# Attention stage of a macaron layer: one ring of six PSUM banks instead of pools of four and two, and new step lists for its first turns

## The diff under test

The four score banks and the two other banks become one ring of six, used by scores and all other PE results in the order of the list, and the places of many steps in the repeated turn move by a few hundredths. Turns -2, -1 and 0 are replaced by three lists: FIRST_INPUT (batch 0's preparation), FIRST_SCORES (batch 0's maxima, batch 1's preparation, and the probabilities of batch 0's first two quads of heads) and SECOND_SCORES (the other two quads, with batch 1's maxima and batch 2's preparation). For batch 0, tiles 0 and 1 are rotated and split on DVE, tiles 2 and 3 on POOL as before; the odd half of x is added on DVE; a `pow` on POOL is issued once ahead of the data; and batch 0's operands are stacked part by part, as each part is ready. The split of batch 0's maxima (NEG 0) stands ahead of batch 1's first rotation on POOL.

```diff
--- before.py
+++ after.py
@@ -694,7 +694,7 @@
 HP = 32
 PAGE = 64
 SCALE = HD ** -0.5
-SCORE_BANKS, MISC_BANKS, OUT_BANKS = 4, 2, 2
+RING_BANKS, OUT_BANKS = 6, 2
 
 
 
@@ -724,18 +724,18 @@
 
 
 Q_TILES, K_TILES = (0, 2), (1, 3)
-PROJECT = [(0.07, ("XT", 0)), (0.11, ("XT", 1)), (0.15, ("LAT", 0)), (0.19, ("Q", 0)), (0.21, ("SWAP", 0)),
-           (0.24, ("K", 0)), (0.27, ("SWAP", 1)), (0.32, ("HIGH", 0)), (0.36, ("Q", 1)), (0.38, ("HIGH", 1)),
-           (0.41, ("SPLIT", 0)), (0.44, ("SPLIT", 1)), (0.44, ("K", 1)), (0.45, ("SWAP", 2)), (0.50, ("SWAP", 3)),
-           (0.60, ("HIGH", 2)), (0.68, ("HIGH", 3)), (0.73, ("SPLIT", 2)), (0.76, ("SPLIT", 3))]
-NEXT_INPUT = [(0.47, ("SUM",)), (0.62, ("STATS", 0)), (0.66, ("STATS", 1)), (0.70, ("STATS", 2)), (0.77, ("STATS", 3)),
-              (0.86, ("NORM",))]
-VALUES = [(0.02, ("V", 0)), (0.05, ("V", 1))]
-TAIL = [(0.09, ("OUT", QUADS - 1)), (0.29, ("AT", 0)), (0.33, ("AT", 1)), (0.40, ("WO", 0)), (0.53, ("WO", 1))]
+PROJECT = [(0.03, ("XT", 0)), (0.055, ("XT", 1)), (0.09, ("LAT", 0)), (0.13, ("Q", 0)), (0.16, ("SWAP", 0)),
+           (0.18, ("K", 0)), (0.22, ("SWAP", 1)), (0.29, ("HIGH", 0)), (0.33, ("Q", 1)), (0.365, ("HIGH", 1)),
+           (0.39, ("SPLIT", 0)), (0.40, ("K", 1)), (0.415, ("SPLIT", 1)), (0.44, ("SWAP", 2)), (0.51, ("SWAP", 3)),
+           (0.61, ("HIGH", 2)), (0.69, ("HIGH", 3)), (0.74, ("SPLIT", 2)), (0.765, ("SPLIT", 3))]
+NEXT_INPUT = [(0.43, ("SUM",)), (0.57, ("STATS", 0)), (0.61, ("STATS", 1)), (0.65, ("STATS", 2)), (0.785, ("STATS", 3)),
+              (0.87, ("NORM",))]
+VALUES = [(0.02, ("V", 0)), (0.07, ("V", 1))]
+TAIL = [(0.11, ("OUT", QUADS - 1)), (0.25, ("AT", 0)), (0.30, ("AT", 1)), (0.44, ("WO", 0)), (0.53, ("WO", 1))]
 ALL_MAXIMA = quads_maxima(range(QUADS))
 MAXIMA = ([((n + 0.5) / len(ALL_MAXIMA), step) for n, step in enumerate(ALL_MAXIMA)]
-          + [(0.58, ("NEG", 0)), (0.72, ("MAX", 0))])
-LATE_MAXIMA = [(0.02, ("NEG", 1)), (0.13, ("MAX", 1))]
+          + [(0.58, ("NEG", 0)), (0.75, ("MAX", 0))])
+LATE_MAXIMA = [(0.02, ("NEG", 1)), (0.15, ("MAX", 1))]
 
 
 def quads_probs(first, last):
@@ -778,12 +778,55 @@
     return out
 
 
-STACKS = [("STACK", 0), ("STACK", 1)]
 ENTERING = PROJECT + NEXT_INPUT
 FULL_TURN = with_stacks(place(OUTPUTS, VALUES + TAIL + ENTERING + MAXIMA + LATE_MAXIMA))
-TURNS = ([(-2, steps_of(ENTERING) + STACKS),
-          (-1, place(steps_of(MAXIMA), VALUES + ENTERING) + STACKS),
-          (0, with_stacks(place(OUTPUTS, VALUES + ENTERING + MAXIMA + LATE_MAXIMA)))]
+
+
+def of_batch(b, steps):
+    return [(b, step) for step in steps]
+
+
+def at_places(b, placed):
+    return [(at, (b, step)) for at, step in placed]
+
+
+def from_to(first, last, steps):
+
+    return [(first + (last - first) * n / len(steps), step) for n, step in enumerate(steps)]
+
+
+FIRST_INPUT = of_batch(-2, [("XT", 0), ("XT", 1), ("Q", 0), ("LAT", 0), ("SWAP", 0), ("K", 0), ("SWAP", 1),
+                            ("Q", 1), ("K", 1), ("SWAP", 2), ("HIGH", 0), ("HIGH", 1), ("SPLIT", 0), ("SPLIT", 1),
+                            ("STACK", 0), ("SWAP", 3), ("SUM",), ("STATS", 0), ("STATS", 1), ("STATS", 2), ("STATS", 3),
+                            ("NORM",)])
+FIRST_SCORES = steps_of(
+    from_to(0.0, 0.36, of_batch(-1, quads_maxima(range(2))))
+    + from_to(0.36, 0.72, of_batch(-1, quads_maxima(range(2, QUADS))))
+    + from_to(0.58, 1.0, of_batch(0, quads_probs(0, 2)))
+    + at_places(-2, [(0.032, ("HIGH", 2)), (0.052, ("HIGH", 3)), (0.082, ("SPLIT", 2)), (0.112, ("SPLIT", 3)),
+                     (0.113, ("STACK", 1))])
+    + at_places(0, [(0.74, ("NEG", 1)), (0.82, ("MAX", 1))])
+    + at_places(-1, [(0.01, ("V", 0)), (0.03, ("V", 1)), (0.05, ("XT", 0)), (0.08, ("XT", 1)), (0.11, ("LAT", 0)),
+                     (0.15, ("Q", 0)), (0.365, ("NEG", 0)), (0.37, ("SWAP", 0)), (0.20, ("K", 0)), (0.38, ("SWAP", 1)),
+                     (0.42, ("HIGH", 0)), (0.33, ("Q", 1)), (0.39, ("K", 1)), (0.40, ("MAX", 0)), (0.46, ("HIGH", 1)),
+                     (0.49, ("SPLIT", 0)), (0.53, ("SPLIT", 1)), (0.54, ("SWAP", 2)), (0.56, ("STACK", 0)),
+                     (0.62, ("SWAP", 3)), (0.68, ("HIGH", 2)), (0.78, ("SUM",)), (0.80, ("HIGH", 3)),
+                     (0.84, ("SPLIT", 2)), (0.88, ("SPLIT", 3)), (0.89, ("STACK", 1)), (0.90, ("STATS", 0)),
+                     (0.91, ("STATS", 1)), (0.92, ("STATS", 2)), (0.93, ("STATS", 3)), (0.95, ("NORM",))]))
+
+
+def with_stack(half, steps):
+
+    out = list(steps)
+    at = max(out.index(("S2", 2 * half + 1, "C", GROUP_BANKS["C"] - 1)), out.index(("SPLIT", K_TILES[half])))
+    return out[:at + 1] + [("STACK", half)] + out[at + 1:]
+
+
+SECOND_SCORES = place(quads_probs(2, QUADS), VALUES + ENTERING + MAXIMA + [(0.06, ("OUT", 1))])
+SECOND_SCORES = with_stack(1, SECOND_SCORES)
+SECOND_SCORES.insert(SECOND_SCORES.index(("SPLIT", K_TILES[0])) + 1, ("STACK", 0))
+TURNS = ([(b, [step]) for b, step in FIRST_INPUT + FIRST_SCORES]
+         + [(0, SECOND_SCORES)]
          + [(b, FULL_TURN) for b in range(1, B - 3)]
          + [(B - 3, with_stacks(place(OUTPUTS, VALUES + TAIL + PROJECT + MAXIMA + LATE_MAXIMA))),
             (B - 2, place(OUTPUTS, VALUES + TAIL + MAXIMA + LATE_MAXIMA)),
@@ -902,9 +945,9 @@
         smax_rest = [sb(f"smax_rest{n}", [P, NT, H // 2]) for n in range(2)]
         smaxT = [sb(f"smaxT{n}", [TOP * H // 2, T], BF16) for n in range(2)]
 
-        p_score = [ps(f"p_score{n}", [P, T]) for n in range(SCORE_BANKS)]
+        p_ring = [ps(f"p_ring{n}", [P, T]) for n in range(RING_BANKS)]
         p_out = [ps(f"p_out{n}", [P, T]) for n in range(OUT_BANKS)]
-        p_misc = [ps(f"p_misc{n}", [P, T]) for n in range(MISC_BANKS)]
+        p_score = p_misc = p_ring
 
         pairs_ready = sem("pairs_ready")
         x_loaded, x_summed, x_stored = sem("x_loaded"), sem("x_summed"), sem("x_stored")
@@ -913,10 +956,10 @@
         rope_ready, high_ready, rest_ready = sem("rope_ready"), sem("high_ready"), sem("rest_ready")
         middle_ready, low_ready = sem("middle_ready"), sem("low_ready")
         stack_loaded = [sem(f"stack_loaded{half}") for half in range(2)]
-        misc_ready = [sem(f"misc_ready{n}") for n in range(MISC_BANKS)]
-        misc_free = [sem(f"misc_free{n}") for n in range(MISC_BANKS)]
-        score_ready = [sem(f"score_ready{n}") for n in range(SCORE_BANKS)]
-        score_free = [sem(f"score_free{n}") for n in range(SCORE_BANKS)]
+        bank_ready = [sem(f"bank_ready{n}") for n in range(RING_BANKS)]
+        bank_free = [sem(f"bank_free{n}") for n in range(RING_BANKS)]
+        misc_ready = score_ready = bank_ready
+        misc_free = score_free = bank_free
         smax_parts_ready = sem("smax_parts_ready")
         smax_loaded = [sem(f"smax_loaded{e}") for e in range(2)]
         quad_done, outT_ready = sem("quad_done"), sem("outT_ready")
@@ -932,7 +975,7 @@
 
         def turns(eng, turn):
 
-            misc, scores = Rotation(MISC_BANKS), Rotation(SCORE_BANKS)
+            misc = scores = Rotation(RING_BANKS)
             for b, steps in TURNS:
                 turn(b, b % 2, steps, misc, scores)
 
@@ -960,26 +1003,41 @@
                             sp.dma_start(to[u][s:SR:len(slots), heads, :],
                                          parts[r][:, part, :]).then_inc(stack_loaded[half], 16)
 
+                last_scores = {}
+
+                def stack_by_parts(half, u):
+
+                    heads = slice(half * H // 2, (half + 1) * H // 2)
+                    for ready, which in ((high_ready, HIGH), (middle_ready, MIDDLE), (low_ready, LOW)):
+                        for r, to, slots in ((Q_TILES[half], qs, Q_SLOTS), (K_TILES[half], ks, K_SLOTS)):
+                            sp.wait_ge(ready, r + 1)
+                            for s, part in enumerate(slots):
+                                if part == which:
+                                    sp.dma_start(to[u][s:SR:len(slots), heads, :],
+                                                 parts[r][:, part, :]).then_inc(stack_loaded[half], 16)
+
                 def turn(b, u, steps, misc, scores):
                     n, j = b + 1, b + 2
-                    last_scores = {}
                     for step in steps:
                         if step[0] in MISC_STEPS:
                             m, used = misc.next()
                         if step[0] in ("S1", "S2"):
                             place = scores.next()
                             if step[0] == "S2":
-                                last_scores[step[1] // 2] = place
-                        if step == ("XT", 1) and ("STATS", 0) in steps:
+                                last_scores[b, step[1] // 2] = place
+                        if step == ("XT", 1) and j + 1 < B:
                             sp.wait_ge(misc_free[m], used + 1)
                             load_x(j + 1)
                         if step[0] == "SUM":
                             store_x(j + 1)
                         if step[0] == "STACK":
```

(62 more changed lines are left out.)

## What the kernel has to compute

```python
x = x + 0.5 * _L0_ffn_ref(_layernorm(x), ...)
x = x + _L0_attn_ref(_layernorm(x), wq, w_down, wk_up, wv_up, wo)
x = x + 0.5 * _L0_ffn_ref(_layernorm(x), ...)

# attention, per batch
q = (x @ wq).reshape(B, T, H, D)
lat = x @ w_down
k = (lat @ wk_up).reshape(B, T, H, D)
v = (lat @ wv_up).reshape(B, T, H, D)
q, k = _apply_rope(q, cos, sin), _apply_rope(k, cos, sin)
scores = jnp.einsum('bqhd,bkhd->bhqk', q, k) * scale
allowed = pages[None, :] <= pages[:, None]          # pages of 64 tokens
scores = jnp.where(allowed, scores, finfo.min)
attn = softmax(scores)
out = jnp.einsum('bhqk,bkhd->bqhd', attn, v).reshape(B, T, E)
return out @ wo
```

## The kernel as it stood

| | |
|---|---|
| time, median of 3 (range) | 2141.75 us (2141.07 to 2145.09) |
| profiled execution: time / span | 2149.97 us / 2147.8 us |
| busy, share of the span | PE 85%, DVE 58%, ACT 50%, POOL 41% |
| PE busy, 575 to 630 us (batch 0 prepared) | 12.12 us of 55 |
| PE busy, 630 to 683 us | 30.08 us of 53 |
| PE busy, 683 to 734 us | 44.96 us of 51 |
| PE busy, 800 to 1400 us (turns all alike) | about 92 to 94 us of each 100 |
| mean granted clock of the profiled execution | 0.939 |

### One profiled run, no edit

One profiled execution on the slowest core, in us unless ns is written; L12 is line 12 of the kernel. 1 busy time (PEld: TensorE's weight loads), 2 busy tenths in 40 slices (PEclk: granted clock), 3 DMA queues, 4 the chain that ended last, 5 costly groups with the idle time before them and its releaser, 6 DMA issues. The chain is left out here.

```text
span 2147.8 us, 33771 instructions
## 1 busy us (share of the span) xinstructions
PE 1815.0 (85%) x11330; PEld 1148.6 (53%) x11330; DVE 1245.0 (58%) x3068; ACT 1075.9 (50%) x2132; POOL 881.5 (41%) x948
## 2 busy tenths in 40 slices
PE   5999997999445899999999999996999998877673
PEld 3665665887322444444444444443566655766662
DVE  4878885434225666666666666671778876322221
ACT  4676762111023777677676667764767765000000
POOL 1101102788555566656665555500011100545554
PEclk9999998999766999999999999998999999889987
DMA  2344435999533333334444434312223431767763
GB/s 79 125 146 131 129 126 146 263 261 263 108 108 89 90 109 110 109 110 117 117 119 117 117 108 121 89 51 81 76 81 110 126 116 55 187 171 173 184 160 42
DMA packets 218232, 269.71 MB, mean 126 GB/s; under 512 B 18378, under 2 KB 185322, under 8 KB 218094
## 3 DMA queue, kind: packets, MB, share of 16 engines
q1 hardware_dynamic: 193518, 230.20, 35.6%
q0 software_dynamic: 24576, 37.77, 9.4%
HBM read 136.17 MB, written 80.25 MB: 101 GB/s over the span
## 5 line engine op out<-in xcount | busy, mean ns | idle before, releaser
L1185 DVE TENSOR_REDUCE a_smax<-a_p_score 128x1 f32<-128x512 f32 (+2 forms) x768 | 352.8, 506 | 140.7 <-PE a_p_score L1255 134.0
L1094 ACT ACTIVATE a_probs<-a_p_score 128x512 f32<-128x512 f32 x640 | 366.3, 610 | 99.2 <-PE a_p_score L1267 97.4
L1255 PE MATMUL a_p_score<-p_ks,p_qs 100*128 100x512 bf16 (+3 forms) x1024 | 252.5, 310 | 43.3 <-DMA p_ks<-a_parts 33.4
L611 ACT ACTIVATE e_silu<-e_p_up 88x256 f32<-88x256 f32 x128 | 48.5, 379 | 470.2 <-PE e_p_up L653 470.2
L653 PE MATMUL e_p_up<-e_xT,h_w 128*88 128x128 f32 x2048 | 269.9, 290 | 0.0
L1267 PE MATMUL a_p_score<-p_qs,p_ks 103*128 103x512 bf16 (+3 forms) x1024 | 248.1, 306 | 12.0 <-ACT a_probs L1094 11.3
L653 PEld LDWEIGHTS e_p_up<-e_xT,h_w 128*88 128x88 f32 x2048 | 253.9, 170 | 0.2
L47 POOL TENSOR_TENSOR f_rstd<-f_mv,eps 128x4 f32<-128x4 f32 x32 | 25.6, 800 | 550.9 <-DVE f_mv L41 546.4
L455 PE MATMUL f_p_up<-f_xnT,f_ws1T 128*128 128x512 f32 x384 | 187.4, 611 | 1.5 <-ACT f_xnT L250 1.5
L625 DVE TENSOR_TENSOR e_hidden<-e_silu,e_p_up 88x256 f32<-88x256 f32 x128 | 53.4, 417 | 230.2 <-ACT e_silu L611 230.2
L575 POOL DMA_INDIRECT e_got<-rows,slot_token x128 | 126.1, 985 | 145.5 <-issue 133.2
(11 more groups left out here) (135 smaller groups left out, 3226.6 us busy)
## 6 DMA issues: line engine op xcount, KB each, us to landing
h_w<-w_in SPq DMA_DIRECT2D x128, 352.0 KB
p_qs<-a_parts SPq DMA_DIRECT2D x192, 128.0 KB, 2.4
p_ks<-a_parts SPq DMA_DIRECT2D x192, 128.0 KB, 2.4
h_w<-w_in SPq DMA_DIRECT2D x128, 176.0 KB
rows<-f_row SPq DMA_DIRECT2D x32, 640.0 KB, 7.0
h_x<-x_in SPq DMA_DIRECT2D x16, 512.0 KB, 5.9
acc<-h_x SPq DMA_DIRECT2D x16, 512.0 KB, 2.8
acc<-blank SPq DMA_DIRECT2D x16, 512.0 KB, 4.1
```

The lines of the kernel that those rows point to most:

```text
L1094: nc.scalar.activation(to[:], p_score[s][:], ACT.Exp, scale=SCALE).then_inc(score_free[s], 1)
L1185: ins = nc.vector.tensor_reduce(smax[:, t, 4 * g + h:4 * g + h + 1], p_score[s][:, at:at + length], AX.X, ALU.max)
L1255: ins = nc.tensor.matmul(p_score[s][:, at:at + length], qs[1 - u][0:SR + MASK, 4 * g + h, t * P:(t + 1) * P], ks[1 - u][0:SR + MASK, 4 * g ...
```

## Measured

Faster: a run takes 2.9% less time than it did.

The changed kernel takes 2085.24 us (median of 4 runs, 2078.74 to 2088.00), the kernel before on the same chips 2143.42 us (median of 4 runs). The ratio is 0.9713, with a 95% interval of 0.9669 to 0.9758: 58 us, or 2.9%, faster. The profiled execution has a span of 2081.1 us against 2147.8.

The account below looks back on a forecast made before the run. The prediction took PE as the attention's fullest engine, starved in its first turns. It summed 21 us (first score), 13 us (packing) and 10 us (repeated turns) to 44 us, all on the path: 2098 us, range 2078 to 2124.

Parts of the forecast that it names:

- The step on the first score: First turns: a shortened first chain starts batch 0's first score at about 609 us, 21 us earlier.
- The step on packing: The 104 us after the first score: PE's 75 us of work packed at 85 to 90% fullness, 13 us less.
- The step on the repeated turn: Repeated turns: MAX 1 moved back by 0.02 and the ring taking some bank waits, about 10 us over twelve turns.
- The way to a slower kernel: Shared ring: late bank readers delay scores 1.5 us per quarter of 14 turns, 84 us; about 2180 us; slower 0.04.

## Afterwards

### Why the time came out in the range, though by other terms than forecast

**The outcome.** The forecast was 2098 us (2078 to 2124) and faster; measured were 2085.24 us, 2.9% under the 2143.42 us of before. The direction and the range held; the sum behind them did not. It gave the first turns 34 us and the repeated turns 10. By the output addition that marks each turn in the timelines, the first turns gained 16.1 us and the twelve repeated turns 37.4. One term was 18 us too large and the other 27 us too small, and that they nearly cancelled, so that the time fell in the range, is luck.

**The main cause.** The repeated turn fell from 51.2 us to 48.6 us, by two things of about equal weight. First, the wait of 2.99 us at MAX 0, in every turn, was taken away: there PE transposes the row maxima, and it stood until POOL had split them. The kernel before with nothing moved but MAX 0 (0.72 to 0.75) and the sum of the next input (0.47 to 0.43) lost this wait entirely, had turns of 49.8 us and ran in 0.9873 of the time of before (0.9815 to 0.9931). Second, with that wait gone, PE ran into the banks, and there the ring pays: with four and two banks in the changed kernel a turn took 49.9 us and the kernel 2107.04 us (0.9792 of before), with a ring of five 49.4 us and 2090.90 us (0.9782), with six 48.6 us and 2085.24 us (0.9713). The order matters. With the new first turns and the old places of the repeated turn, a turn took 52.3 us with the ring and 52.4 us without it (medians), and PE waited 3.8 us for POOL in each with the ring and 3.1 us without: my reading is that with the ring PE only came to MAX 0 sooner. The granted clock was 0.95 to 0.98 in both.

Over the whole attention, from its start to its last output addition, the traces add up so: 903.7 us before, 878.9 us with the two places moved, 867.2 us with all of the change but the ring, 847.7 us with all of it. That is 24.8, 11.7 and 19.5 us, 56 in sum. Of the 11.7 us, 10.6 stand in the first turns; of the ring's 19.5 us, 14.9 are in the twelve repeated turns, 3.6 in the first turns and 1.0 in the last. The Trainium skill (Perfetto Trace Analysis, Optimizing Tensor Performance, Matmuls) says that independent groups of matmuls should rotate through different PSUM banks, so that the reading of one overlaps with the next. This case agrees, with a limit beside it: one rotation over six banks in place of rotations over four and two gave 1.3 us a repeated turn, but only once the wait for POOL was gone.

**The step on the first score was right.** It was put at about 609 us, 21 us earlier, from the early `pow`, the addition on DVE, the stacking ahead of the next sum and a first half that does not share POOL. It started at 609.27 us, 20.4 us earlier. The first two were given about 5 us: from the start of the addition to the end of POOL's scales for batch 0 it took 9.9 us before and 5.1 us after. The second engine weighs little: with batch 0 rotated on POOL alone, the first score came only 3.8 us later and turn 1's addition 1.8 us later, counted from the start, and the kernel took 2084.29 us. The rest of the gain belongs to the order, and the stacking by parts that no longer waits for the next input; these were not taken apart.

**The step on packing failed.** It took another 13 us from filling PE in the next 100 us (18 us less a third, which is 12). Instead, from the first score to turn 1's addition the changed kernel took 140.2 us where the kernel before took 135.6, so that some 4.5 us were given back (counted from the start of each attention, 20.6 us at the first score and 16.1 us at turn 1's addition). The changed kernel's timeline shows one place, inside its new turn 0:

```profile
703.71 0.62 ACT L1206 CAST a_parts<-a_qk 128x512 bf16<-128x512 f32 x1 [5.43 <-POOL a_qk L1116]
...
705.36 0.61 PE L1358 MATMUL a_p_ring<-p_qs,p_ks 103*128 103x384 bf16 x2 [2.23 <-ACT a_probs L1161]
...
709.35 0.58 PE L1412 MATMUL a_p_ring<-p_ident,p_smax_parts 128*128 128x128 bf16 x4 [3.38 <-POOL p_smax_parts L1099]
```

and the stretch from 688 to 714 us (length, busy PE, PEld, DVE, ACT, POOL, clock, DMA share, GB/s):

```profile
688.00:714.00 26.00, 17.70 (x97) 6.36 (x93) 18.40 (x46) 11.91 (x22) 24.99 (x26) 0.75 0.29 82
```

POOL is busy for 24.99 of 26 us, with batch 2's rotation and split, the sum of the next input and the split of the maxima. ACT, which follows the same list, stands for 5.43 us at that batch's cast with scores ready behind it, and PE waits for ACT (2.23 us) and for the split of the maxima (3.38 us). The forecast took PE's 75 us of work at 85 to 90% fullness as the length of the stretch and allowed 5 us for the chains of DVE and POOL. In the rows above POOL is the full engine, and it holds PE up directly and through ACT's place in the list. That its load is the limit there is read from the trace and was not tried by itself. The clock is a second candidate: it was 0.75 in these 26 us, and 0.87 from 683 to 734 us where the kernel before had 0.93. Without the ring turn 1's addition came 3.6 us later still, so the ring is not what gave the time back.

**The step on the repeated turn named the wrong wait and was four times too small.** It read the 33.6 us that PE waits for the split in 800 to 1400 us and gave them to MAX 1, the same step for the other half of the maxima, early in the turn, whose move by 0.02 would save about 1 us of each. The timeline has MAX 0 with the 2.99 us, behind a POOL that does a 2.36 us sum and two rotations first; MAX 1 has no wait at all there. By its own terms the step was also added up loosely, as 1 us in each of twelve turns is already more than the 10 us that it gives. MAX 0's later place and the sum's earlier place work together (POOL's split began 6.9 us after the output addition before, 5.1 us after it now). The bank waits, 8.8 us from 800 to 1400 us in the kernel before, were taken as all that a ring could save. From 800 to 1200 us they were 6.4 us in the kernel before and 19.4 us once the two places were moved: the wait for POOL had given the banks time to come free.

**The clock added a part that the sum did not have.** In the kernel before, some of the 3 us waits are followed at once by a stretch at half clock, and turns from 1073 us on take up to 52.9 us instead of 51.2: the twelve turns total 621.3 us, where twelve at 51.22 us would be 614.6. I put these 6.7 of the 37.4 us down to the clock. With only the first turns changed, the same turns, with nearly the same wait for POOL (24.7 us in eight turns against 23.9), took 628.2 us, and the kernel was just 0.37% faster (ratio 0.9963, 0.9931 to 0.9995) although turn 1 had gained 13.6 us. Where the wait is gone and the new places are kept, a turn's length hardly moves: 49.89 to 49.91 us with four and two banks, 48.33 to 48.86 us with the ring. One turn is an exception, 50.47 us in the kernel that rotates batch 0 on POOL alone, in a stretch with a mean clock of 0.98.

**The way to a slower kernel** was a late reader of one bank holding up the shared ring. The forecast priced it at 1.5 us in each quarter of a turn, 6 us a turn. It came about only in small: in the changed kernel PE's scores wait for ACT's copy of the transposed maxima, which holds a bank of the ring, for 6.5 us in the 10.3 turns from 800 to 1300 us, 0.6 us a turn, and the kernel with four and two banks shows no such wait. Against that all waits for banks together fell from 2.8 us a turn with four and two banks (22.5 us in eight) to 2.4 us with the ring (24.6 us in the 10.3 turns), the longest 1.4 us.

### What to carry to other kernels

In a pipeline in which every engine walks one list, find for each wait the instance, not only the line: the timeline around one wait tells which step it is and what the other engine did just before, and two places moved by a few hundredths can take 1.3% off the time (ratio 0.9873). Remove the wait for another engine first and share the buffers second: with that wait still there, the shared ring did not shorten the repeated turn and only made the wait longer (3.8 us against 3.1). When a filling stretch is rewritten, sum the work of every engine in it, not only that of the engine which is the fullest in the repeated turns.

### What the runs showed of the hardware

A wait of 3 us on PE cost more than its length where TensorE's clock fell behind it. In the kernel before, from 1076 us (columns as above):

```profile
1076.00:1080.00 4.00, 2.44 (x22) 1.24 (x14) 3.83 (x12) 1.18 (x3) 3.73 (x5) 1.00 0.94 303
1080.00:1084.00 4.00, 2.57 (x25) 1.28 (x26) 0.76 (x2) 2.99 (x6) 3.58 (x7) 0.88 0.59 181
1084.00:1088.00 4.00, 3.83 (x20) 1.04 (x18) 3.42 (x10) 3.27 (x7) 3.16 (x6) 0.69 0.02 4
```

and PE's own rows there:

```profile
1081.43 0.38 PE L1321 MATMUL a_p_misc<-p_ident,p_smax_parts 128*128 128x128 bf16 x4 [2.99 <-POOL p_smax_parts L1041]
...
1084.19 0.63 PE L1267 MATMUL a_p_score<-p_qs,p_ks 103*128 103x512 bf16 x1
```

PE stood for 2.99 us, and soon after a 512-column score took 0.63 us instead of 0.38: the granted clock had gone from 2.4 to 1.2 GHz for a few us. One turn earlier, at 1030.21 us, the same 2.99 us wait was followed by no fall. The turn with the fall took 51.7 us, the one without it 51.2 us. With the ring and the old places the wait was up to 3.9 us and the mean clock 0.95 to 0.97 in each 100 us; with the new places it was 1.00 in each 100 us from 800 to 1400 us, with and without the ring. The Trainium skill (TensorE: Matmul & The Clock Gate, What's actually happening) has the array's clock gated by how busy the engine has been recently; the rows agree in direction, as the fall shown here comes right behind a gap in PE's work. They do not say how much of a gap it takes: the kernel before with MAX 0 and the sum moved had a mean clock of 0.98 in most of these stretches without any wait above 1.2 us from 800 to 1200 us, and its turns from 817 us on stayed at 49.8 to 49.9 us.

The first `pow` on POOL in the attention was preceded by 3.85 us of idle time that is put down to issue; once the change issues one early, the one on the path begins right behind its input. The addition of 128x1024 values took 2.34 us on POOL and 1.23 us on DVE. From the timeline of the changed kernel:

```profile
578.32 1.23 DVE L1233 TENSOR_TENSOR a_x<-a_x,a_x_odd 128x1024 f32<-128x1024 f32 x1 [17.55 <-DMA a_x_odd<-acc]
...
581.73 0.20 POOL L48 TENSOR_TENSOR a_shift<-a_mv,minus_one 128x4 f32<-128x4 f32 x1
582.08 1.01 POOL L50 TENSOR_TENSOR a_rstd<-a_rstd,minus_half 128x4 f32<-128x4 f32 x1
```
